# The spread bias of the first expert stage, added from a table in memory instead of by a product per tile

### Which function is being tuned?

```python
def _L0_ffn_ref(x, ...):
    ...
    probs = softmax(z_bn @ Wr + br)
    idx = argmax(probs)                       # one expert per sequence b
    gate = probs[b, idx]
    h = relu(einsum('bsd,bdh->bsh', z, W_down[idx]) + b_down[idx][:, None, :])
    y = einsum('bsh,bhd->bsd', h, W_up[idx]) + b_up[idx][:, None, :]
    return y * gate[:, None, None]            # added to the residual stream x
```

### What does the change do?

Coefficients times bias rows is now computed once for all 64 sequences (64 x 128), copied out by ScalarE, stored to memory by SyncE's queue, and loaded back with each sequence's row repeated over its 64 partitions, into a part of `ctx_sb` that is free then (four loads of 512 KB). GpSimd adds it to `x_sb`, group by group, and VectorE's addition of the up projection waits for that. The product per tile and GpSimd's `ctok` copies are gone. The store and loads stand in SyncE's queue between the filling of `xs` and the packing of the weights.

```diff
+        up_bias = nc.dram_tensor("up_bias", (2, TILES * C), F32, kind="Internal").ap()
+        ub_sb = sb("ub_sb", [B, C])
+        ub_rows = [ctx_sb[:, 0:TILES * C // 2], ctx_sb[:, TILES * C // 2:TILES * C]]
-        ctok = [flat[0][s][0:E, 0:GW] for s in range(2)]
@@ SyncE
+            sp.wait_ge(c_ub_sb, 1)
+            sp.dma_start(up_bias.rearrange("h (t c) -> t h c", c=C), ub_sb[:, :]).then_inc(c_ub_out, 16)
+            sp.wait_ge(c_ub_out, 16)
+            for i in range(2):
+                for h in range(2):
+                    sp.dma_start(ub_rows[i][h * S:(h + 1) * S, :],
+                                 up_bias[h:h + 1, i * TILES * C // 2:(i + 1) * TILES * C // 2].to_broadcast(
+                                     [S, TILES * C // 2])).then_inc(c_ub_in, 16)
@@ GpSimd
             pool.wait_ge(c_spread_s, 1)
-            with pool.Fori(0, GROUP_TURNS) as t:
-                for s in range(2):
-                    g = 2 * t + s
-                    pool.wait_ge(c_h, 2 * CH0 * t + s + 1)
-                    nc.gpsimd.tensor_copy(ctok[s].rearrange("p (b q) -> p b q", q=S),
-                                          spread(coefT[:, bass.ds(g * 2 * G, 2 * G)], S)).then_inc(c_tok, 1)
+            pool.wait_ge(c_ub_in, 16 * 4)
+            for g in range(GROUPS):
+                half, at = 2 * g // GROUPS, g % (GROUPS // 2) * GW
+                nc.gpsimd.tensor_tensor(xt(g * G, G), xt(g * G, G), ub_rows[half][:, at:at + GW], ALU.add).then_inc(c_xb, 1)
@@ ScalarE
+            act.wait_ge(c_ub, 1)
+            nc.scalar.activation(ub_sb[:, :], quad[0:B, 0, 0:C], ID).then_inc(c_ub_sb, 1)
@@ VectorE
                     dve.wait_ge(c_y, 2 * t + s + 1)
+                    dve.wait_ge(c_xb, 2 * t + s + 1)
                     v.tensor_tensor(xt(g * G, G), wide[s][:, 0, :], xt(g * G, G), ADD).then_inc(c_upd, 1)
@@ TensorE
             ins.then_inc(c_spread, 1)
+            mm(quad[0:B, 0, 0:C], coefT[:, :], bup2[:, :], start=True, stop=True).then_inc(c_ub, 1)
             pe.wait_ge(c_spread_s, 1)
+            pe.wait_ge(c_ub_sb, 1)
@@ TensorE, up projections
                     pe.wait_ge(c_hm, 2 * (CH0 * t + CH0 - 1) + s + 1)
-                    pe.wait_ge(c_tok, 2 * t + s + 1)
                     for j in range(G):
                         y = wide[s][:, 0, j * C:(j + 1) * C]
                         for c in range(CH0):
-                            mm(y, hr[s][:, c, j * P:(j + 1) * P], wup2[:, c, :], start=(c == 0), stop=False)
-                        ins = mm(y, ctok[s][:, j * P:(j + 1) * P], bup2[:, :], start=False, stop=True)
+                            ins = mm(y, hr[s][:, c, j * P:(j + 1) * P], wup2[:, c, :], start=(c == 0), stop=(c == CH0 - 1))
                     ins.then_inc(c_y, 1)
```

More of the change, by code:

```diff
@@ L295, in perceiver_kernel @@
         c_coefT, c_spread, c_spread_s = sem("c_coefT"), sem("c_spread"), sem("c_spread_s")
-        c_tok, c_h, c_relu, c_hm, c_y, c_upd = sem("c_tok"), sem("c_h"), sem("c_relu"), sem("c_hm"), sem("c_y"), sem("c_upd")
+        c_ub, c_ub_out, c_ub_in, c_xb = sem("c_ub"), sem("c_ub_out"), sem("c_ub_in"), sem("c_xb")
+        c_ub_sb, c_h, c_relu, c_hm, c_y, c_upd = sem("c_ub_sb"), sem("c_h"), sem("c_relu"), sem("c_hm"), sem("c_y"), sem("c_upd")
         d_ctx, d_normed, d_turned, d_xT, d_proj, d_qk = (two("d_ctx"), sem("d_normed"), sem("d_turned"), sem("d_xT"),
```

### What does the profiler show before the change?

One profiled execution on the slowest core, in us unless ns is written; L12 is line 12 of the kernel. 1 busy time (PEld: TensorE's weight loads), 2 busy tenths in 40 slices (PEclk: granted clock), 3 DMA queues, 4 the chain that ended last, 5 costly groups with the idle time before them and its releaser, 6 DMA issues.

```text
span 1105.7 us, 39621 instructions
## 1 busy us (share of the span) xinstructions
PE 920.6 (83%) x15683; PEld 782.4 (71%) x15683; DVE 748.1 (68%) x1939; ACT 456.3 (41%) x1249; POOL 479.6 (43%) x637
## 2 busy tenths in 40 slices
PE   2599999879679989999999999999995546199990
PEld 1377777657446668889998888999985545199990
DVE  6779999749834427899888766666654565256664
ACT  1256666535322304455555445454543000044440
POOL 2656666720200232334435344344441366546662
PEclk9889999969679988999999999999988555599995
DMA  7000000039730000000000000000000011468866
GB/s 259 0 1 1 0 0 0 1 124 388 218 69 0 0 0 17 15 14 14 15 17 16 7 4 1 0 0 0 0 3 3 22 49 47 148 183 250 254 198 229
DMA packets 37087, 71.00 MB, mean 64 GB/s; under 512 B 9142, under 2 KB 22767, under 8 KB 37016
## 3 DMA queue, kind: packets, MB, share of 16 engines
q1 hardware_dynamic: 32472, 61.57, 17.7%
q0 software_dynamic: 4544, 8.47, 2.2%
HBM read 41.35 MB, written 33.26 MB: 67 GB/s over the span
## 4 chain that ended last, share of the span: by engine, by line
PE 45%; issue 19%; DVE 15%; POOL 15%; DMA 2%; ACT 2%; POOLq 1%; SPq 0%; DVEq 0%; ACTq 0%
PE bank L1488 7%; POOL ys L648 6%; PE bank L1503 6%; PE quad L1442 3%; PE quad L1466 3%; PE quad L1345 2%; PE bank L1434 2%; DVE big L940 2%; POOL rstd L506 2%; DVE rowbuf L1152 2%; PE bank L1317 2%; PE quad L1348 1%; PE bank L1545 1%; POOL xs L640 1%; PE quad L1443 1%
## 5 line engine op out<-in xcount | busy, mean ns | idle before, releaser
L612 POOL TENSOR_TENSOR qm<-xT,hm 128x512 f32<-128x512 f32 x64 | 66.7, 1042 | 238.8 <-ACT xT L772 124.7
L1110 DVE TENSOR_REDUCE sm<-quad 128x8 f32<-128x1024 f32 (+1 forms) x128 | 117.2, 957 | 78.3 <-PE quad L1466 78.2
L747 ACT ACTIVATE probsT<-bank 128x512 f32<-128x512 f32 (+1 forms) x256 | 145.7, 595 | 19.3 <-PE bank L1503 19.0
L1503 PE MATMUL bank<-id_sb,big 128*128 128x128 f32 (+1 forms) x1024 | 147.5, 277 | 0.6 <-issue 0.4
L1503 PEld LDWEIGHTS bank<-id_sb,big 128*128 128x128 f32 (+1 forms) x1024 | 117.4, 142 | 3.8 <-issue 1.5
L1102 DVE TENSOR_TENSOR big<-quad,sm 128x1024 f32<-128x1024 f32 (+1 forms) x128 | 116.6, 952 | 0.0
L648 POOL DMA_INDIRECT ys<-ysl,ys_row x78 | 76.9, 985 | 49.5 <-issue 32.8
L1119 DVE RECIPROCAL rd<-bank 128x128 f32<-128x128 f32 x64 | 61.0, 954 | 44.7 <-ACT ysb L766 44.6
L640 POOL DMA_INDIRECT xs<-rowbuf,xs_row x64 | 61.9, 968 | 43.7 <-DVE xs_row L1196 26.3
L506 POOL TENSOR_TENSOR rstd<-st_v,neg_half 128x8 f32<-128x8 f32 (+1 forms) x14 | 36.2, 2586 | 96.6 <-DVE st_v L857 96.6
L1488 PE MATMUL bank<-probsT,ones 128*32 128x64 f32 (+1 forms) x4096 | 72.5, 222 | 6.4 <-issue 6.4
(11 more groups left out here) (260 smaller groups left out, 2126.1 us busy)
## 6 DMA issues: line engine op xcount, KB each, us to landing
xs<-rowbuf SPq DMA_DIRECT2D x34, 520.0 KB, 6.6
ctx_sb<-wpack SPq DMA_DIRECT2D x39, 450.0 KB, 4.1
xr<-xs SPq DMA_DIRECT2D x39, 130.0 KB, 3.1
ctx_sb<-in_ctx SPq DMA_DIRECT2D x4, 768.0 KB, 8.7
ctxT_s<-in_ctxT SPq DMA_DIRECT2D x32, 96.0 KB, 1.9
x_sb<-in_x SPq DMA_DIRECT2D x4, 512.0 KB, 7.3
feat_T<-ys SPq DMA_DIRECT2D x4, 512.0 KB, 6.4
ctx_sb<-ys SPq DMA_DIRECT2D x4, 512.0 KB, 7.2
```

What stands on the lines that cost most here:

```text
L612: nc.gpsimd.tensor_tensor(qm[s][:, :, :, :], xT[s][:, 256:384].rearrange("p (b q) -> p b q", b=2).unsqueeze(2).to_broadcast([P, 2, RH, S]) ...
L747: nc.scalar.activation(pT[(c - 1) % 2][0:keys, r * 512:(r + 1) * 512], T_ps[r % 2][0:keys, :], EXP).then_inc(d_pTs, 1)
L1110: v.tensor_reduce(top, scores, AX_X, MAX).then_inc(d_nmx, 1)
L1503: ins = nc.tensor.transpose(T_ps[r % 2][0:keys, m * P:(m + 1) * P], logits[:, m, :], ident_ap)
```

### How fast was the old version?

| | before |
|---|---|
| median of three runs | 1106.52 us |
| profiled execution: its own time | 1107.55 us |
| its span in the trace | 1105.7 us |
| mean granted TensorE clock | 0.891 |
| TensorE busy (products) | 920.6 us, 83% |
| VectorE busy | 748.1 us, 68% |
| GpSimd busy | 479.6 us, 43% |
| ScalarE busy | 456.3 us, 41% |

### What was expected?

The prediction took TensorE's down and up projections to pace the expert stage: 1106.5 us less 13.1 us for 32 bias products plus 0.4 us for the later start gave 1093.8 us, range 1090.5 to 1098.5 us.

### What happened to the run time?

New time over old: 0.9885, so faster.

The changed kernel took 1094.18 us (median of four runs, 1092.78 to 1094.73) against 1106.51 us before (four runs, 1104.16 to 1109.62): a ratio of 0.9885, 95% interval 0.9858 to 0.9911, or 12.3 us less. The profiled execution took 1092.78 us with a span of 1090.7 us, 15.0 us less than the span of before.

A forecast was written before the change was run, and what follows sets the result against it.

The forecast's parts named there:

- The mechanism: Expert stage, four turns from 312.4 us: TensorE sets the pace, nothing else fills the bias product's time, and following serial work moves forward whole.
- main term: Up projections on TensorE: removing each tile's fifth product, the bias product, saves 0.41 us, over 32 tiles 13.1 us.
- GpSimd's additions: Adding the bias in the expert stage: about 1.04 us per 128x512 add, the first done near 325 us.
- the loads: Bias detour through memory: four loads of 512 KB take about 8 us with their latency and land near 324 us.
- VectorE's first addition: First turn's up projections, starting at 323.3 us, 4.4 us a group: VectorE asks for the bias near 328 us.
- The later start of the first turn: Ahead of the first turn: one product (about 0.5 us) and a short ScalarE copy replace VectorE's 0.42 us copy; 0.4 us later.
- The strongest way to slower: Repeated-row loads serialize at 7 us each, bias near 344 us, TensorE stalls about 16 us, near 1110 us; slower by over 0.5%: 0.03.

### Why the prediction came out in number, and where two of its steps failed

**The mechanism held in the main.** The forecast was that TensorE sets the pace of the first expert stage, that a bias product per tile is pure cost, and that the time moves forward as a whole: 1093.8 us forecast, 1094.18 us measured (1106.51 before). TensorE did set the pace, except ahead of the second turn's up projections, where it waited 3.42 us. In the profiled executions the span fell by 15.0 us, the stage by 15.6 us (82.89 to 67.28 us), and what lies behind it took 711.1 us against 710.4. The main cause of the measured gain is the 32 bias products gone from the pacing engine: with these products and GpSimd's copies for them taken out of the kernel before and nothing put in their place, the stage was 19.4 us shorter.

**The size of the main term was wrong.** The prediction took 0.41 us a tile, 13.1 us in all, by reading from the start of the bias product to the start of the next tile's products. It is 0.60 us and 19.1 us (0.60 x 32, from 12.02 us of up projections a turn to 7.25). Every product leaves two records in the trace. In the kernel before, the records of one tile's products start every 0.11 us, but 0.20 to 0.21 us passed from the last of them to the first of the bias, between the two of the bias, from there to the next tile's first, and from that one to its second. The reading took the two middle steps, 0.41 us, and left out that each of the two outer ones was 0.1 us longer than without the bias product. So the cost of an instruction in a pipelined engine is the difference of two periods, not the stretch behind its own start: 1.502 us a tile with it, 7.25 / 8 = 0.906 us without. The period without it could have been estimated ahead, from the spacing of 0.11 us inside the tile: 8 x 0.11 = 0.9 us.

With the bias product kept but padded with zeros from 8 to 128 rows, a turn's up projections took 9.03 us, or 1.13 us a tile, and all four turns' 12.0 us less than before, nearly what the prediction gave to removing the product. More than half of the cost (0.37 of 0.60 us) was thus in the 8 rows among products of 128 rows. The Trainium skill, "TensorE: Matmul & The Clock Gate", section "LDWEIGHTS (loading the stationary operand)", says that the time of a weight load goes by its columns and not by its rows. By the durations of the single loads the trace agrees (181 to 184 ns for 8 rows, 186 to 192 for 128), but the spacing of the products does not follow them.

**A cost was missing.** The prediction priced GpSimd's additions at 1.04 us each (1.27 us measured alone) and asked only whether they come in time. They did: the loads had landed at 326.4 us (forecast 324), and VectorE's first addition, which GpSimd's first released, started at 327.91 us (the prediction had it near 328) and held up nothing on TensorE. But all eight additions ran in one go until 337.16 us, across VectorE's scaling of the second turn. Both engines read two on-chip inputs there, and the scaling went from 0.69 to as much as 1.75 us an instruction. TensorE then waited 3.42 us in place of 0.76, or 2.66 us longer, after which its granted clock fell to 0.50, which cost 1.63 us more: 4.3 us given back. When each turn's additions were held until its scaling was done, with the transfers still running (1.00 MB from 334 to 342 us), the scaling took 0.69 us, the granted clock of the second turn stayed full and the stage took 63.13 us, 4.15 us less. When instead the packing transfers were kept out of that stretch, the slow instructions (up to 1.75 us) and a wait of 2.63 us stayed. So it is the two engines and not the transfers.

The Trainium skill, "SBUF — State Buffer", section "Who interferes with whom", says that a VectorE instruction with two SBUF inputs contends with a GpSimd instruction that reads SBUF, that one with at most one SBUF input does not (outside its 2-port modes), and that DMA does not contend with engines. SBUF is the on-chip memory that holds the tiles; PSUM is the one that TensorE writes its sums to. The traces agree on all three: the scaling went to 1.75 us, VectorE's addition of one SBUF and one PSUM input took 0.69 us in the middle of GpSimd's additions (at 327.91 us), and scaling beside busy DMA took 0.69 us.

**The rest of the sum.** The later start of the first turn, forecast at 0.4 us, came to 0.55 us: 3.24 us from the spread of the coefficients to the first down projection, 2.69 us before. In the profiled execution the routing ahead of it ran 0.7 us earlier, and the first turn's down projections took 0.66 us less, with more clock granted (0.77 against 0.72). The strongest way to slower, loads of a repeated row landing one behind another at 7 us each, did not happen: each took a median of 8.0 us, but overlapped, and all four were in 12.5 us after the first was issued.

So it was luck that the forecast met the time within 0.4 us. A main term 6 us too small and a missing cost of 4.3 us went against each other, and the stage still fell by 15.6 us where the sum had 12.7 (13.1 less 0.4). The median of the whole kernel fell by only 12.3 us, 3.3 us less than the stage did, and that shortfall hid the rest of the error. Where the 3.3 us went is not shown: the runs of the kernel before alone spread from 1104.16 to 1109.62 us, but in all five edited kernels the median fell by less than the stage, by 1.1 to 7.0 us.

### What carries over to other kernels?

Price a product by the period of the pattern with it and without it, and look at its row count: among products of 128 rows, one of 8 rows can cost more than two of full height (0.60 us against 2 x 0.22). Padding the 8 rows with zeros, with no detour through memory and no addition on GpSimd, gave 12.4 us in the median, as much as the whole change (12.3). Before work is moved to an idle engine, look at what runs beside it there: in this stage GpSimd's additions were better held until VectorE's scaling of the turn was done, which needed one wait and gave 4.2 us in the stage. And a gain of a few microseconds is read in its stage, with a look at what the granted clock did in all the others.

### What did the runs show of the hardware that was not expected?

- Two records of 8 rows among records of 128 rows: starts 0.20 to 0.21 us apart at the change to 8 rows, between the two, at the change back and once more behind it, against 0.11 us among the 128-row ones; padded with zeros the spacing was 0.11 us throughout.
- VectorE's float32 product of two on-chip inputs of 128x512 took 0.68 us alone and 1.58 to 1.75 us beside GpSimd's additions, which themselves took 1.27 us alone and up to 1.73 us.
- After 3.42 us without work TensorE's granted clock fell to 0.50 (1.2 GHz) for some microseconds, in the one execution profiled; after 2.63 us without work, in the kernel with the packing moved, the following up projections took their full-clock 7.25 us.
- A kernel with 19.4 us less in one stage was only 13.7 us shorter in its span, with granted clocks of 0.96 and 0.94 in two later stretches of 50 us whose counterparts in the changed kernel had 1.00. What makes the clock of such stretches differ between traces stays open.
